# Keys before values in the last slice, and attention's first loads behind both

### What is the reference?

```python
x = x + ln(attn(ln(x), Wq, Wk, Wv, Wo))
x = x + ln(ffn(ln(x), gate_w, up_w, down_w, gate_s, up_s, down_s))
# attn:
q = split_heads(x @ Wq.T); k = split_heads(x @ Wk.T); v = split_heads(x @ Wv.T)
q = rope(q); k = rope(k)
scores = einsum('bhqd,bhkd->bhqk', q, k) / sqrt(dk)      # causal
ctx = einsum('bhqk,bhkd->bhqd', softmax(scores), v)
return merge_heads(ctx) @ Wo.T
```

### Which lines change?

In the last slice (index 7) the sixteen K and R steps come first and the sixteen V steps behind them. The loads of `vsb[0]`, `ksb[0]` and `ksb[1]`, which were issued between the stores of the fourth and the fifth key head, are issued behind all steps: the two key loads after the last value matmul and the key stores, the value load after the value stores. The load of the query rows `lnq` stays behind the first V step of the slice, the table load behind the last R step.

```diff
-        STEPS += [("V", 7, i) for i in range(16)]
         for h in range(H):
             STEPS += [("K", 7, h), ("R", 7, h)]
+        STEPS += [("V", 7, i) for i in range(16)]
...
-                        if s == 7 and i == 3:
-
-                            sp.wait_ge(v_mm, 128)
-                            for j in range(4):
-                                sp.wait_ge(v_st[j], 16 * ((127 - NVX - j) // 4 + 1))
-                            sp.dma_start(out=vsb[0][:], in_=v_scr[0].rearrange("p k (a c) -> p k a c", a=2)
-                                         ).then_inc(vsb_ld[0], 16)
-                            for j in range(2):
-                                sp.wait_ge(k_st[j], 16 * 29)
-                                sp.dma_start(out=ksb[j][:], in_=k_scr[j]).then_inc(ksb_ld[j], 16)
...
+                sp.wait_ge(v_mm, 128)
                 for i in range(4):
                     sp.wait_ge(k_st[i], 16 * 32)
+                for i in range(2):
+                    sp.dma_start(out=ksb[i][:], in_=k_scr[i]).then_inc(ksb_ld[i], 16)
+                for i in range(4):
+                    sp.wait_ge(v_st[i], 16 * ((127 - NVX - i) // 4 + 1))
+                sp.dma_start(out=vsb[0][:], in_=v_scr[0].rearrange("p k (a c) -> p k a c", a=2)
+                             ).then_inc(vsb_ld[0], 16)
+
                 for h in range(2, H):
```

### What does the profiler show before the change?

The page is one execution under the profiler, slowest core; times in us unless marked ns, Lnnn a source line. Parts: engine busy times, 40 slices in busy tenths (PEclk is TensorE's granted clock), DMA queues, the critical chain, the costliest instruction groups (busy, mean ns, idle before and its releaser), DMA issues.

```text
span 2450.1 us, 37741 instructions; the slowest of 8 cores (2431.9 to 2450.1 us)
## 1 busy us (share of the span) xinstructions
PE 2352.0 (96%) x14720; PEld 1226.0 (50%) x14720; DVE 915.7 (37%) x1608; ACT 576.8 (24%) x749; POOL 92.2 (4%) x192
## 2 busy tenths in 40 slices
PE   5999999999999997899999999999999999999998
PEld 3444444444444443577878744444444444444443
DVE  7334356555555405655555366111111111001134
ACT  3000221212111110477767733111011111000002
POOL 1000000000000001000000000010000000000000
PEclk9999999999999998999999999999999999999999
DMA  9972422323222149343442533384443434254435
GB/s 244 176 109 74 127 91 86 100 63 97 82 78 80 48 112 202 100 105 88 139 105 88 110 150 137 70 144 80 73 83 69 86 69 81 64 98 77 78 83 210
DMA packets 95228, 254.57 MB, mean 104 GB/s; under 512 B 9040, under 2 KB 58320, under 8 KB 82640
## 3 DMA queue, kind: packets, MB, share of 16 engines
q0 software_dynamic: 24768, 102.77, 24.5%
q1 hardware_dynamic: 70288, 149.39, 19.0%
HBM read 300.23 MB, written 54.66 MB: 145 GB/s over the span
## 4 chain that ended last, share of the span: by engine, by line
PE 82%; DMA 6%; DVE 6%; SPq 2%; issue 2%; ACT 1%; DVEq 0%; ACTq 0%; POOL 0%; POOLq 0%
PE psD L461 7%; PE psA L449 7%; PE psC L461 7%; PE psB L449 7%; PE psE L476 4%; DMA k_scr<-kout 3%; PE psE L594 3%; PE psA L609 3%; PE psD L600 3%; PE psA L600 3%; PE psE L600 3%; PE psA L594 3%; PE psB L594 3%; PE psB L600 3%; PE psC L594 3%; PE psE L609 3%
## 5 line engine op out<-in xcount | busy, mean ns | idle before, releaser
L449 PE MATMUL psA<-lnT,wk_sb 128*128 128x512 bf16 x1024 | 234.0, 384 | 21.3 <-DVE t L713 15.4
L461 PE MATMUL psC<-wv_sb,lnT 128*128 128x512 bf16 x1024 | 234.8, 383 | 8.4 <-ACT vout L661 8.4
L461 PE MATMUL psD<-wv_sb,lnT 128*128 128x512 bf16 x1024 | 233.1, 381 | 3.4 <-ACT vout L661 3.4
L449 PE MATMUL psB<-lnT,wk_sb 128*128 128x512 bf16 x1024 | 229.5, 379 | 0.0
L449 PEld LDWEIGHTS psA<-lnT,wk_sb 128*128 128x128 bf16 x1024 | 100.9, 99 | 145.5 <-issue 28.6
L461 PEld LDWEIGHTS psC<-wv_sb,lnT 128*128 128x128 bf16 x1024 | 100.3, 99 | 129.2 <-issue 13.7
L461 PEld LDWEIGHTS psD<-wv_sb,lnT 128*128 128x128 bf16 x1024 | 100.1, 98 | 123.3 <-issue 6.0
L669 ACT ACTIVATE esb<-psB 128x1024 bf16<-128x1024 f32 x144 | 147.5, 1024 | 60.5 <-PE psB L490 60.2
L449 PEld LDWEIGHTS psB<-lnT,wk_sb 128*128 128x128 bf16 x1024 | 100.2, 98 | 120.3
L669 ACT ACTIVATE esb<-psA 128x1024 bf16<-128x1024 f32 x144 | 147.5, 1024 | 48.6 <-PE psA L490 48.2
L711 DVE TENSOR_TENSOR t<-psA,tab 128x512 f32<-128x512 f32 x64 | 44.3, 692 | 301.9 <-PE psA L449 227.4
(11 more groups left out here) (160 smaller groups left out, 2842.5 us busy)
## 6 DMA issues: line engine op xcount, KB each, us to landing
xt<-xk SPq DMA_DIRECT2D x24, 1024.0 KB, 5.4
gsb<-wg POOLq DMA_DIRECT2D x44, 512.0 KB, 5.2
usb<-wu POOLq DMA_DIRECT2D x44, 512.0 KB, 7.2
dsb<-wd POOLq DMA_DIRECT2D x44, 512.0 KB, 5.7
vsb<-v_scr SPq DMA_DIRECT2D x8, 2064.0 KB, 15.1
k_scr<-kout SPq DMA_DIRECT2D x128, 128.0 KB, 2.0
ksb<-k_scr SPq DMA_DIRECT2D x16, 1024.0 KB, 6.6
v_scr<-vout SPq DMA_DIRECT2D x117, 129.0 KB, 2.9
```

What stands on the lines that cost most here:

```text
L449: mm = pe.matmul(bank[ku % 4], wk_sb[:, i, dc, :], lnT[s % 2][:, dc, :], start=dc == 0, stop=dc == DC - 1)
L461: mm = pe.matmul(bank[4 + vu % 2], lnT[s % 2][:, dc, 128 * j:128 * (j + 1)], wv_sb[:, q, dc, :], start=dc == 0, stop=dc == DC - 1)
```

### How fast was the old version?

| | |
|---|---|
| median of 3 runs | 2462.16 us (2459.32 to 2637.35) |
| the profiled execution's own time | 2451.66 us |
| its span, slowest core (all cores) | 2450.1 us (2431.9 to 2450.1) |
| TensorE matmul busy | 2352.0 us (96%) |
| VectorE busy | 915.7 us (37%) |
| ScalarE busy | 576.8 us (24%) |
| DMA, mean over the span | 104 GB/s |
| the chain that ended last | TensorE 82%, DMA 6%, VectorE 6% |

### Did it help?

New time over old: 0.9937, so faster.

The changed kernel takes 2445.91 us (median of 7 runs, 2443.01 to 2601.63) against 2462.16 us before: 0.9937 of the time, 95% interval 0.9923 to 0.9951, or about 15.5 us less. Runs in which one die or both went at a lower clock are left out of this and every other ratio; they make the upper ends of the spreads. The profiled execution has a span of 2441.5 us on its slowest core, core 2; the rows of the kernel before are from its slowest core, core 5.

The account below looks back on a forecast made before the run. TensorE was taken to set the time around the last slice, held up by attention's first loads in the DMA queue. 41.6 us beyond key work less a 21 us tail gave about 21 us gain: 2441 us, 2431 to 2455 in 8 of 10 cases.

Parts of the forecast that it names:

- 41.6 us of the old stretch: Last slice, first key head to first product with values: 96.9 us, of which sixteen key heads need only 55.3 us.
- A tail of about 21 us: After the last value: two key loads and first value load overlapping, about 21 us; bounds 17 and 28 us.
- The 3.4 us for which TensorE waits among the values: Last slice's value half: TensorE's 3.4 us wait on value evictions stays, query rows still loading behind the first value block.
- its unlikely slow case: Query weights spill into the value half, value stores queue behind query rows, TensorE stands 12.6 us again; tail 28, about 2466 us.

### Why was the prediction right, and which term was mis-sized?

The main cause of the gain is that attention's first loads no longer stand in front of the key stores. Before, 4.1 MB of them were queued behind the fourth key head's store. The stores behind them took about 31 us where the median key store takes 2.0, the four key buffers stayed full, VectorE couldn't rotate, and TensorE stood 12.6 us for a bank. With the loads moved behind all steps and the old order kept, this wait was gone on all eight cores and the kernel took 0.9956 of the time before, about 11 of the 15.5 us. With the 4 MB of query rows loaded at that place in the new order, the wait was back at 23 us and the kernel took 0.9998.

The forecast was 2441 us with a range of 2431 to 2455; 2445.91 was measured, a gain of about 15.5 us where 21 had been summed. Point by point:

- *41.6 us of the old stretch, from the first key head of the slice to the first product with values, are not key work.* Right, on the slowest core. It was 12.6 us of wait, 3 us of a slower step behind it, and a tail of 25.7 us between the last key head and that product.
- *A tail of about 21 us, set by the loads behind the last value.* The size was close, 19.2 us, in part by luck, for the reason was another. TensorE's own work fills it: 1.1 us for the last value copy, 13.8 us of queries, then scores, 2.1 us of waiting for the first exponential, and the first product. No wait for a load is in it, though the value load came just in time: issued at 984.40 us, it took at least 15.6 us, and the product began at 1000.41. The swap's own part lies here. With the old order and the loads moved, the tail was still 25.2 to 26.8 us, with gaps for the rotations behind the keys, for the table's load (8.0 us) and for the value load. With the values last, rotations and table come under the values, and 6 us go. The next point takes nearly as much back, so what the swap itself adds to the moved loads is not clear of the noise (0.9956 with an interval of 0.9942 to 0.9970 against 0.9937 with 0.9923 to 0.9951).
- *The 3.4 us for which TensorE waits among the values stay and only swap places.* This term was mis-sized. It became 8.3 us, and the slower block behind it lost 2.4 us (6.04 against 3.62), where before it had lost 1.7 (5.30 against 3.62). These 5.6 us are the miss, as far as the slowest cores show it: 21 - 5.6 + 1.8 of shorter tail is 17, near the 16.5 us by which the stretch from the slice's start to the first value product became shorter on the slowest core (157.3 us before, 140.8 after). The query weights come in under the keys; with the keys first, their last 0.8 MB still came in when the 4 MB of query rows were queued. The value store behind the rows then took 23.97 us, against 19.01 before. The rotation table's load stands right ahead of the rows in both kernels, so it doesn't explain the difference. With the rows loaded 13 us later, the wait was back at 0.5 to 3.7 us by core and the kernel took 0.9909 of the time before. With the rows loaded in two halves, behind the fifth and the tenth value block, the wait was gone and the kernel took 0.9897. The forecast had named this spill only as its unlikely slow case; in part, it was the ordinary one.

In the kernel before, the value store in the chain that ended last, and the block behind the wait (start us, us, what):

```profile
860.73 19.01 DMA v_scr<-vout
...
880.55 5.30 PE psD L461 x16
```

The DMA of the changed kernel between 921 and 944 us, while the value store waits (packets, MB, share of 16 engines; q0 carries the query weights, q1 the loads and stores):

```profile
q1 hardware_dynamic: 2361, 5.41, 81.5%
q0 software_dynamic: 216, 0.75, 19.0%
```

The kernel before, between 861 and 879 us, in the same wait:

```profile
q1 hardware_dynamic: 2069, 4.63, 100.5%
```

q0 takes 19% of the engines in the changed kernel and doesn't appear in the kernel before.

### What carries over to other kernels?

A large load in a queue can delay the stores issued behind it; where those stores free the buffers of a running stage, an upper estimate of the price is the store's new landing time less what the buffers bridge. TensorE stood somewhat less than that here, with four buffers at 3.45 us a step, 13.8 us: 8.3 us where a value store of 23.97 us less 13.8 us gives 10.2, and 23.6 us where a key store of 42.29 us less 13.8 us gives 28.5 (with the query rows loaded among the keys). The four buffers bridged 2 MB of loads (no gap) but not always 4 MB (gaps of up to 4.2 us with no other queue busy, and 8.7 to 23.6 us with the query weights coming in all the while). When two halves of a stage swap places, price again each wait in the place to which it moves: what else is in flight there decides its size.

### What was not expected of the hardware?

Between two busy queues, the queue's bandwidth went with the size of its packets. Beside the query weights on a queue of their own, the queue of attention's first loads, with packets of 6.4 KB on average, got 159 GB/s (4.45 MB in 28 us); with the query rows loaded at the same place, and packets of 3.4 KB, it got 110 GB/s (3.86 MB in 35 us). The two queues moved nearly the same count of packets each time (653 and 692, then 994 and 1132). So nearly as many bytes behind the fourth key head's store cost 12.6 us of wait in one kernel and 23.6 us in the other. No run changed the packet size alone, so that it is the packets which set the share is read from these counts and not tested by itself.

A wait on TensorE can also cost behind itself. In the changed kernel, after the 8.3 us wait among the values, the mean granted clock of 940 to 960 us was 0.74 of full, so part of that stretch went at the lower of the two levels, 1.2 GHz instead of 2.4 GHz, and a block took 6.04 us where the others took 3.62. The windows of the changed kernel (stretch, length; busy us of TensorE, its weight loads, VectorE, ScalarE and GpSimd, each with a count; granted clock, DMA share, GB/s):

```profile
940.00:960.00 20.00, 12.48 (x47) 5.24 (x48) 0.00 (x0) 2.35 (x4) 0.00 (x0) 0.74 0.44 93
960.00:980.00 20.00, 20.00 (x95) 9.06 (x93) 0.00 (x0) 3.53 (x6) 0.00 (x0) 1.00 0.14 40
```
